# Earlier fills, later first tile loads, rank sums between the last tiles, and shifted slots in the block

**Profile.** The page is one execution under the profiler, slowest core; times in us unless marked ns, Lnnn a source line. Parts: engine busy times, 40 slices in busy tenths (PEclk is TensorE's granted clock), DMA queues, the critical chain, the costliest instruction groups (busy, mean ns, idle before and its releaser), DMA issues.

```text
span 1490.2 us, 20458 instructions
## 1 busy us (share of the span) xinstructions
PE 1436.9 (96%) x6682; PEld 1170.6 (79%) x6682; DVE 1261.7 (85%) x1775; ACT 1094.9 (73%) x1165; POOL 713.4 (48%) x397
## 2 busy tenths in 40 slices
PE   7999999999999999999997999999999999999998
PEld 6887787887877878887875788888887777777777
DVE  4888889889889889888896789898888987778797
ACT  4777767767767767777674878787877777778676
POOL 0005244334433442452442276867676784666631
PEclk9999999999999999999999999999999999999999
DMA  9999999999999999999998899999998988877348
GB/s 340 343 324 386 364 392 369 370 386 354 374 385 354 374 383 357 380 372 369 379 342 324 323 334 320 355 318 344 318 325 311 320 307 326 297 263 261 110 106 179
DMA packets 127335, 489.44 MB, mean 328 GB/s; under 512 B 26456, under 2 KB 32216, under 8 KB 126142
## 3 DMA queue, kind: packets, MB, share of 16 engines
q1 hardware_dynamic: 115422, 457.43, 84.2%
q0 software_dynamic: 11808, 30.71, 6.9%
HBM read 456.00 MB, written 40.99 MB: 334 GB/s over the span
## 4 chain that ended last, share of the span: by engine, by line
PE 63%; DVE 13%; ACT 9%; issue 7%; POOL 3%; DMA 2%; SPq 2%; ACTq 0%; DVEq 0%; POOLq 0%
PE p_agg L476 16%; PE p_agg L471 15%; PE p_agg L472 15%; DVE s_a_lo L931 7%; ACT s_a_hi L717 4%; POOL zs L1346 2%; ACT s_xtok L733 2%; PE p_hid L564 2%; PE p_hid L566 2%; PE p_hid L565 2%; ACT s_rows L762 1%; POOL rr L1355 1%; PE p_y L580 1%; PE p_hid L453 1%; PE p_y L581 1%
## 5 line engine op out<-in xcount | busy, mean ns | idle before, releaser
L931 DVE TENSOR_TENSOR s_a_lo<-s_raw,s_a_hi 128x1500 fp32r<-128x1500 f32 x520 | 884.3, 1718 | 108.2 <-PE p_agg L476 70.6
L717 ACT ACTIVATE s_a_hi<-s_raw 128x1500 fp32r<-128x1500 f32 x520 | 749.6, 1454 | 203.3 <-PE p_agg L476 189.2
L471 PE MATMUL p_agg<-s_a_hi,s_h_hi 128*128 128x500 f32 x1560 | 626.9, 402 | 4.1 <-ACT s_a_hi L717 4.1
L472 PE MATMUL p_agg<-s_a_hi,s_h_lo 128*128 128x500 f32 x1560 | 607.8, 390 | 0.0
L476 PE MATMUL p_agg<-s_a_lo,s_h_hi 128*128 128x500 f32 x1560 | 447.1, 395 | 13.8 <-DVE s_a_lo L931 11.5
L476 PEld LDWEIGHTS p_agg<-s_a_lo,s_h_hi 128*128 128x128 f32 x1560 | 287.6, 189 | 98.1 <-DVE s_a_lo L931 43.3
L1355 POOL DMA_INDIRECT rr<-s_ysb,s_dests x192 | 278.9, 1453 | 175.0 <-DVE s_ysb L1170 125.5
L471 PEld LDWEIGHTS p_agg<-s_a_hi,s_h_hi 128*128 128x128 f32 x1560 | 295.0, 189 | 63.9 <-ACT s_a_hi L717 6.2
L472 PEld LDWEIGHTS p_agg<-s_a_hi,s_h_lo 128*128 128x128 f32 x1560 | 295.2, 189 | 57.4 <-issue 3.2
L1346 POOL DMA_INDIRECT zs<-s_rows,s_idx x136 | 233.1, 1714 | 205.5 <-DVE s_idx L1089 157.3
L1322 POOL TENSOR_TENSOR s_gt<-s_ebase,s_gt 125x32 f32<-125x32 f32 x20 | 127.8, 6390 | 89.5 <-DVE s_gt L1015 86.0
(11 more groups left out here) (215 smaller groups left out, 1292.7 us busy)
## 6 DMA issues: line engine op xcount, KB each, us to landing
s_raw<-adj SPq DMA_DIRECT2D x520, 750.0 KB, 6.5
s_wraw<-w SPq DMA_DIRECT2D x56, 256.0 KB
s_zt<-zs SPq DMA_DIRECT2D x48, 264.0 KB, 3.7
out_s<-rr POOLq DMA_DIRECT2D x12, 512.0 KB, 10.3
s_xtok<-x_tok SPq DMA_DIRECT2D x20, 256.0 KB, 6.7
s_xt<-x_t SPq DMA_DIRECT2D x20, 250.0 KB, 6.3
zs<-s_early SPq DMA_DIRECT2D x18, 264.0 KB, 5.5
out_s<-s_x1s SPq DMA_DIRECT2D x17, 256.0 KB, 6.0
```

What stands on the lines that cost most here:

```text
L471: mm(o, h_hi[:, k * D:(k + 1) * D], hi, start=(k == 0), stop=False)
L472: mm(o, h_lo[:, k * D:(k + 1) * D], hi, start=False, stop=False)
L717: fn(a_hi[:, n % HIS, :], raw[:, n % RAW, :], ACT.Copy).then_inc(hi_made, 1)
L931: tt(a_lo[:, n % LOS, :], raw[:, n % RAW, :], a_hi[:, n % HIS, :].bitcast(F32), ALU.subtract)\
```

**Timings so far.**

- median of three runs: 1490.46 us (1488.32 to 1493.43)
- the profiled execution's own time: 1491.99 us
- its span: 1490.2 us
- TensorE matmul busy: 1436.9 us, 96%
- VectorE busy: 1261.7 us, 85%
- ScalarE busy: 1094.9 us, 73%
- GpSimd busy: 713.4 us, 48%
- moved by DMA: 489.44 MB, mean 328 GB/s
- TensorE in the chain that ended last: 63% of the span

**Task.**

```python
x = x + relu(adj @ (item_feat @ W_item.T + b_item) + layernorm(x) @ W_user.T + b_user)   # adj 10000 x 10000
xf = layernorm(x)                       # (10000, 128)
probs = softmax(xf @ gate_w + gate_b)   # 8 experts
cw = top-2 probabilities of each row, zeros elsewhere
x = x + sum_e cw[:, e] * (gelu(xf @ W1[e] + b1[e]) @ W2[e] + b2[e])     # hidden size 256
```

**Modification.** The fills of a group's region ends begin at chunk 0 instead of 4 of their block and wait for the first part of the table only. The first tile and weight loads come later (chunk 10, was 8), and the wait for the scatters and the whole table now stands ahead of them; the first layer of a group's first tile moves from chunk 9 to 11, with the other tiles of the group after it. The first six pairs of rank sums leave the end of GpSimd's program and are issued behind the sends of the last six tiles, rank 0 first. The first norm's statistics of a block are made at chunk 23 of the block before; the token load, the tail's load and split, the steps of the top-2 choice, prefix, slots and table move to other chunks.

```diff
@@ -53,11 +53,11 @@
 NTHR = max(hi - lo for lo, hi in GROUPS) * UB // T + 1
 CWR = 32
 
-X1_AT, X1T_AT, X1S_AT, BN1_AT, BN2_AT, FIN_AT, LG_AT, LN2_AT = 1, 1, 4, 3, 4, 7, 8, 9
-TAILHI_AT, TAILLO_AT, SOFT_AT, TOP1_AT, TOP2_AT, LN1_AT = 6, 7, 12, 13, 14, 11
-PREFIX_AT, LN1T_AT, SLOT_AT, LN1C_AT = 15, 13, 17, 16
-TABLE_AT = (17, 18, 19)
-XT_LOAD, X1S_STORE, TAIL_LOAD, XTOK_LOAD = 8, 10, 20, 25
+X1_AT, X1T_AT, X1S_AT, BN1_AT, BN2_AT, FIN_AT, LG_AT, LN2_AT = 1, 1, 4, 23, 4, 7, 8, 9
+TAILHI_AT, TAILLO_AT, SOFT_AT, TOP1_AT, TOP2_AT, LN1_AT = 20, 21, 12, 14, 16, 11
+PREFIX_AT, LN1T_AT, SLOT_AT, LN1C_AT = 17, 13, 19, 16
+TABLE_AT = (19, 20, 21)
+XT_LOAD, X1S_STORE, TAIL_LOAD, XTOK_LOAD = 8, 10, 2, 22
 LAG = 2
 GS = 19
 RS = 6
@@ -65,8 +65,9 @@
 XR = 8
 
 
-FILL_AT = [(hi + 1) * CH + 4 for lo, hi in GROUPS]
-FIRST_W1 = [at + E // 2 + 1 for at in FILL_AT]
+FILL_AT = [(hi + 1) * CH for lo, hi in GROUPS]
+FIRST_ZT = [(hi + 1) * CH + 10 for lo, hi in GROUPS]
+FIRST_W1 = [at + 1 for at in FIRST_ZT]
 STEP = [(FIRST_W1[1] - FIRST_W1[0]) / NTG[0], (NCH - 2 - FIRST_W1[1]) / NTG[1]]
 W1_AT = [FIRST_W1[g] + int(STEP[g] * i) for g in range(2) for i in range(NTG[g])]
 NI = NT + ND
@@ -76,7 +77,7 @@
 ZT_AT = [w - 3 for w in W1_AT[:NT]]
 SPLIT_AT = [w - (1 if o < NT else 2) for o, w in enumerate(W1_AT)]
 W_LOAD = [0, 0] + [w + 5 for w in W1_AT[:NT - 2]] + [NCH - 3, NCH - 2]
-ZT_LOAD = [0, 0] + [max(W1_AT[k - 2] + 5, FILL_AT[k >= NTG[0]] + E // 2) for k in range(2, NT)]
+ZT_LOAD = [0, 0] + [max(W1_AT[k - 2] + 5, FIRST_ZT[k >= NTG[0]]) for k in range(2, NT)]
 LAST = NCH + ND + 5
 
 
@@ -323,6 +324,9 @@
                     sp.wait_ge(w_split, o - 1)
                 else:
                     sp.wait_ge(h_prod, CH + 1)
+                    sp.wait_ge(tab_made, 2)
+                if o == NTG[0]:
+                    sp.wait_ge(tab_made, 4)
                 if BIAS <= o < NT:
                     sp.wait_ge(gelu_done, o - BIAS + 1)
                     sp.wait_ge(yt_made, o - BIAS + 1)
@@ -338,10 +342,12 @@
                     sp.wait_ge(turned, k - 1)
                     sp.wait_ge(ext_made, 2 * (k - 1))
                 if k == 0:
-                    sp.wait_ge(filled, 16 * E)
                     sp.wait_ge(spare_filled, 16 * 2)
-                if k == NTG[0]:
-                    sp.wait_ge(filled, 2 * 16 * E)
+                if k in (0, NTG[0]):
+                    g_ = int(k > 0)
+                    sp.wait_ge(tab_made, 2 * (g_ + 1))
+                    sp.wait_ge(scattered, 2 * 16 * SUBS * GROUPS[g_][1])
+                    sp.wait_ge(filled, 16 * E * (g_ + 1))
                 r = sp.value_load(tab[0:1, 0, k:k + 1], min_val=0, max_val=ZROWS - T)
                 sp.dma_start(zt[:, k % 2, :, :].rearrange("p s w -> p (s w)"),
                              zs[bass.ds(r, T), :].rearrange("(p s) w -> p (s w)", s=SUBS))\
@@ -353,8 +359,7 @@
 
             def fill_end(g, e):
                 if e == 0:
-                    sp.wait_ge(scattered, 2 * 16 * SUBS * GROUPS[g][1])
-                    sp.wait_ge(tab_made, 2 * (g + 1))
+                    sp.wait_ge(tab_made, 2 * g + 1)
                 r = sp.value_load(fillat[0:1, g, e:e + 1], min_val=0, max_val=SPARE0[g] - T)
                 sp.dma_start(zs[bass.ds(r, T), :].rearrange("(p s) w -> p (s w)", s=SUBS),
                              fill.rearrange("p s w -> p (s w)")).then_inc(filled, 16)
@@ -401,17 +406,17 @@
                 if b + 1 < BLOCKS:
                     if c == XT_LOAD:
                         load_xt(b + 1)
-                    if c == TAIL_LOAD:
-                        load_tail(b + 1)
                     if c == XTOK_LOAD:
                         load_xtok(b + 1)
+                if c == TAIL_LOAD and b >= 1:
+                    load_tail(b)
                 if c == X1S_STORE and 1 <= b <= S:
                     store_x1(b - 1)
                 for g_ in range(2):
                     if 0 <= n - FILL_AT[g_] < E // 2:
                         fill_end(g_, 2 * (n - FILL_AT[g_]))
                         fill_end(g_, 2 * (n - FILL_AT[g_]) + 1)
-                if n == FILL_AT[0] + E // 2:
+                if n == FIRST_ZT[0]:
                     load_w(0)
                     load_w(1)
                     for k in range(2):
@@ -1254,8 +1259,10 @@
                         dve.wait_ge(b2_lo, 1)
                         nc.vector.tensor_copy(b2p[0:CWR // 2, :], zh[0:CWR // 2, 0:D].bitcast(F32))\
                             .then_inc(b2_split, 1)
-                if n < NCH and c == BN1_AT + (4 if b == 0 else 0):
-                    stats1(b)
+                if n == 7:
+                    stats1(0)
+                if c == BN1_AT and b + 1 < BLOCKS:
+                    stats1(b + 1)
                 if b >= 1 and n < NCH:
                     post(b - 1, c)
                 if n < NCH:
@@ -1331,7 +1338,7 @@
                     for j in range(2):
                         pool.wait_ge(sent[j], 16 * SUBS * tiles_of(j, NTG[0] if i < PAIRS else NT))
                 else:
-                    pool.wait_ge(rank0_added, 16 * (PAIRS + 1))
+                    pool.wait_ge(rank0_added, 16 * (PAIRS + (i == PAIRS)))
                 rows_of = slice(first * T, last * T), slice(k * RANK + first * T, k * RANK + last * T)
                 out, new = (t[rows, :].rearrange("(p s) d -> p (s d)", p=P) for t, rows in zip((out_s, rr), rows_of))
                 gp.dma_start(out, new, max_dma_last_dim=8192, accum_op=ALU.add).then_inc((rank0_added, rank1_added)[k], 16)
@@ -1391,11 +1398,17 @@
                 for k in range(NT):
                     if YOUT_AT[k] == n:
                         send(k)
+                        i = k - (NT - PAIRS)
+                        if 0 <= i < PAIRS // 2:
+                            add_rank(2 * i, 0)
+                            add_rank(2 * i + 1, 0)
+                        elif i >= PAIRS // 2:
+                            add_rank(2 * i - PAIRS, 1)
+                            add_rank(2 * i - PAIRS + 1, 1)
             power_of_rs(BLOCKS)
             power(BLOCKS - 1)
-            for k in range(2):
-                for i in range(PAIRS + 1):
-                    add_rank(i, k)
+            add_rank(PAIRS, 0)
+            add_rank(PAIRS, 1)
 
 
 def kernel(**inputs):
```

**Outcome.** Run time went down by 1.7%.

The changed kernel takes 1467.63 us (median of six runs, 1460.35 to 1469.93) against 1492.44 us for the kernel before in the same runs: ratio 0.9829, 95% interval 0.9807 to 0.9851, so 25 us faster. The profiled execution is the fastest of the six, 1460.35 us; its span is 1458.5 us, 31.7 us under the 1490.2 us of before.

A forecast was written before the change was run, and what follows sets the result against it. The prediction took TensorE as the limit through most of the span, except at the two fills. From 1490.5 us it took 10 us for the fills and added 1 us for rank sums: 1481.5, forecast 1481 us, range 1472 to 1489.

The forecast's parts named there:

- Together 15 us can be won, I count two thirds: 10 us: At the two fills: 15 us of lost TensorE time and lowered clock could be won, two thirds counted, 10 us.
- The queue waits for the scatter, then the tile load waits for the fills: First fill: SyncE's queue waits for the last scatter, then for landed fills before the first tile, holding adjacency loads; 8.8 us lost.
- The clock: Behind the fills: lowered granted clock costs 2 us more at the first fill and 1.7 us more at the second.
- The other shifts of statistics, tail and selection sit on engines with slack: nothing: Moved statistics, tail and selection steps in the blocks: their engines have slack, so no effect on the time, nothing.
- A few us of delay may hold VectorE: I charge 1 us: Twelve rank sums among GpSimd's last tile sends: their issues delay the last norm's power and may hold VectorE, 1 us charged.

**Why the prediction was wrong.**

**The outcome and its main cause.** I forecast 1481 us (1472 to 1489) and the change measured 1467.6 us. The main cause is the one that I named, the waits of SyncE's queue around the two fills and the tile loads behind them, but it is worth twice what I gave it. With this part alone (fills from chunk 0, their wait for the scatters moved to the first tile's load, first tile two chunks later) the old kernel fell from 1491.8 to 1471.9 us; with this part alone undone, the changed kernel took 1487.8 us. A second cause, which I had set to nothing, is VectorE's crowding in three neighbouring chunks of every block: with the steps of the top-2 choice, prefix, slots and table put back into their old chunks, the changed kernel took 1478.0 us.

**"Together 15 us can be won, I count two thirds: 10 us": the term was mis-sized; 20 us were measured.** Three things were wrong in it. First, the discount: I took off a third because fills, tiles and weights must still be carried while the DMA engines are full, but nearly all went. TensorE's waits for tile loads and for ScalarE's splits in blocks 12 to 19, where both fills lie, fell from 14.4 to 1.9 us. Second, the clock, below: 5.6 us where I had counted 3.7. Third, I had looked at one short stretch at each fill, and 2.5 us more came from waits for VectorE, which fell from 15.9 to 13.4 us over these blocks. By length, blocks 12 to 16, with the first fill, became 10.9 us shorter, where my term gives 7.2 us (two thirds of 10.8), and blocks 17 to 19, with the second, 9.1 us, where it gives 2.8 us (two thirds of 4.2).

**"The queue waits for the scatter, then the tile load waits for the fills": the mechanism held at the first fill, and both halves count there.** Moving only the first tile two chunks later in the old kernel, with the fills left behind the scatters, gave 12.8 of the 20 us. The DMA share ahead of the fills stayed low (0.61, was 0.58), and block 13, where the first fill lies, took 5.3 us longer than with both waits gone. At the second fill the queue stood still for 9.6 us in the old kernel (1193.9 to 1203.5 us), which I hadn't measured, and TensorE waited 3.7 us for tile loads behind it. The move of the tile alone took this hold away, through the changed phase between GpSimd's sends and its scatters. But the hold isn't the whole loss there: with a hold of 6.1 us and the tiles in their old places TensorE still idled 18.2 us in blocks 17 to 19 (17.2 us before), and with the tiles two chunks later 6.6 to 7.4 us. A good part of it goes with where a tile's steps fall among VectorE's, which I hadn't considered; no run parts it from the hold.

**The clock.** I counted 2 us behind the first gap and 1.7 us behind the second. In the trace before, the granted clock is at 0.50, which is 1.2 GHz, from 813.2 to 820.0 us, in and behind the 6.6 us that TensorE waited for the first tile, again from 833.7 to 837.1 us, behind a wait of 1.5 us, and from 1226.2 to 1229.6 us, behind one of 2.5 us. I had missed the second of these. After the change it is 1.00 in all of these blocks. The Trainium skill, on the page "TensorE: Matmul & The Clock Gate", section "HAM oscillation — how this bites in real kernels", describes this pattern: waits for DMA between groups of matmuls let the clock drop, and the next group starts slow. The trace agrees, with two such drops at the first fill and one at the second before, and none there after.

**"The other shifts of statistics, tail and selection sit on engines with slack: nothing": failed for the selection, held for the rest in the blocks without tiles.** VectorE's share of 85% is an average. In chunks 12 to 14 of a block it needed 8.01 us, 2.67 us each, where the chunks around them start every 2.04 us. TensorE's weight loads waited for its splits 12.2 us in six such blocks, and 5.7 us after the change. That the two buffers of the rest parts are too few for it is my reading, not tried. Blocks 1 to 11 took 57.9 us each, and 57.1 us with the steps spread out: 8.9 us together, and in all 10 us by the medians of the changed kernel with and without it. That the choices stand two chunks apart isn't what it takes: at chunks 15 and 16, adjacent, the block still took 57.1 us. It is open whether three heavy chunks in a row or their place in the block is the rule. The moved statistics and tail changed no block from 1 to 11 by more than 0.1 us.

**"A few us of delay may hold VectorE: I charge 1 us" for the rank sums: right in sign, too small, and mostly by another way.** I priced the delay of the last norm's power by GpSimd's issues. In one pair of traces the power did come 7.7 us later, but VectorE waited for it no more than 0.2 us. What cost time was that the sums filled the DMA engines (share 1.02, where it is 0.22 without them) as the last stage began, and that its weight loads and the last sends landed late, for 6.3 and 5.4 us of waits in one trace. For the weights this is the traffic; for the sends it may be GpSimd's issues as well. With the sums back at the end, the changed kernel took 1461.0 us, 4 us less by the ratios to before and 6.7 us by the medians. At the end of the old kernel they had run beside TensorE and landed before the last output was stored. The Trainium skill, on the page "DMA: Bandwidth & Descriptors", section "Issuing engines are not separate DMA queues", says that transfers of all issuing engines run on the same 16 DMA engines and interleave; the trace agrees, as with sums issued by GpSimd in flight a weight load issued by SyncE took 9.4 us to land, while without the sums no engine waited for a weight there.

**The sum as measured:** 20 us from the fills, 10 us from the choices, less 4 to 7 us for the rank sums, makes 23 to 26 us against 25 measured. The part that I got least right is not a single price but the search: I looked for idle TensorE in large gaps and took the evenly spread loss of 0.8 us a block for normal.

**What to carry to other kernels.**

A wait in an in-order load queue is looked for in the queue's own timeline, at every place where it occurs, and TensorE's idle time in the stretches behind it is sorted by what it waited for. Not all that goes away with such a wait was its doing: moving a stage by two chunks also moves its steps against those of every other engine. Where a pipeline is two to three buffers deep, compare the time that each engine needs over as many neighbouring steps with the bottleneck's pace: an engine that is 85% busy on average can still set the pace three steps in a row. Work moved off the end is only worth moving if the end waits for it; put early, its traffic may meet the loads of the next stage.

**What the runs showed of the hardware.**

- Eight indirect scatters of one block took GpSimd from 1179.8 to 1199.2 us in one place, where two of them were issued in 4.83 and 5.25 us and the others in 0.95 to 1.53 us; of the 136 scatter issues of the kernel before, these two and one of 5.35 us are the only ones over 3 us. The DMA share was 1.00 and 0.98 beside the two long ones, but also 0.99 beside three short ones, so it alone doesn't explain them. The cause wasn't tried.
- The six runs of the changed kernel spread by 9.6 us (1460.35 to 1469.93), and the slower ones show the lower mean granted clock: 0.998 in the fastest, 0.994 to 0.995 in the four at 1467 us and more. Time at the lower clock stands at the start of the last stage: the profiled executions of the changed kernel show 3.4 us at half clock there, with the rank sums between the tiles and with them at the end alike, and the kernel before shows none. With the choices adjacent, an execution of 1468.98 us at a mean clock of 0.994, it is 10.2 us, and the last stage took 98.7 us instead of 92.7. So the slower executions of the changed kernel may lose their time there; why wasn't tried.
